# A recurrent convolution and a 13x13 depthwise convolution: three loads moved to ScalarE's queue, epsilon given as a bias, dummy matmuls resized, and one small VectorE step moved to a later row

## The chip, the cores and the metric

One core of a Trainium2 chip. TensorE (PE) multiplies matrices; VectorE (DVE), ScalarE (ACT) and GpSimd (POOL) work on tiles in the core's memory; SyncE (SP), ACT and POOL issue DMA transfers. The metric is the device time of one execution in microseconds (us), lower is better. Times that are called "at 8.52" count from the first instruction of the profiled execution.

## The reference

Two layers over x of shape (16, 96, 16, 16), all in float32. The first is a row LSTM. A masked 1x3 convolution makes four gates of 48 features from x, and each of the 16 image rows adds a 1x3 convolution of the hidden row above it:

```
h = conv(x, w_i2s * mask_i2s)            # 192 gate channels, shuffled
def step(carry, h_row):
    _h, c = carry
    s = conv(_h, w1) + h_row
    o, f, i, g = split(sigmoid(s), 4)
    c = f * c + i * g
    _h = o * tanh(c)
x = x + conv1x1(out_h, w_skip * mask_skip) + b_skip
```

The second is a sum of seven depthwise convolutions (13x13, 5x5, twice 7x7, three 3x3 with dilations up to 5), each with its own batch norm:

```
inv = gamma * rsqrt(var + 1e-5)
out = sum over branches of dwconv(x) * inv + (beta - mean * inv)
```

Since all is linear, the seven kernels with their `inv` fold into one 13x13 kernel per channel, and the seven shifts into one bias per channel.

## The kernel before, in words

The 16 images are two streams of 8, and each stream's row is a tile of 128 pixels. In the recurrence PE makes the gates of a row by three matmuls into one bank: the centre taps with part of the left ones (`conv_a`, masked by `mi`), the part that needs the hidden row (`conv_l`, `wg[:, 1]`), and the right-hand taps (`conv_r`, `wg[:, 2]`). ACT takes the sigmoid (`gates`) and the tanh, DVE does `products`, `state` and `hidden`, PE transposes the new h (`transpose_h`), ACT copies it back for the next row (`h_out`). The two streams alternate, and `skip` and `residual` of the row before fill in. Each engine's program is written out in order, with semaphores between them; nothing is scheduled by a planner.

Ahead of the loop stand the loads. SP issues the centre taps, the first x, both outer taps in one load, and the other x groups. POOL issues the batch norm's four vectors (`bnv`), the identity, the skip weights, the depthwise weights (`wd`) and `picks`. ACT issues the mask. PE runs dummy matmuls on zeros (`keep_warm`) before the first gates and, at the end of the recurrence, while DVE turns y around (`turn`), ahead of the depthwise part.

Beside the loop POOL prepares the second layer. `inv` comes from DVE and ACT (variance plus epsilon, square root, reciprocal); POOL corrects it by one Newton step, makes `shift`, folds the seven kernels into `folded`, copies that to `parted`, and then clears one half of the Toeplitz tile `toep` by four memsets of 32 partitions each (`pool.memset(toep[32 * q:32 * (q + 1), :, 1 - q % 2], 0.0)`). SP sends `parted` out to a table and reads it back into the other half of `toep`. DVE sums `shift` to `bias` and spreads it to `bias_of` with `picks`; in the kernel before it does so in the recurrence, after row 2. PE needs `bias_of` only behind row 15, and the matmuls of the depthwise part need `toep`.

Of the kernel before, what the change touches and what calls it, by code (L numbers as in the profile page):

```python
# [31 lines left out]
ACT = mybir.ActivationFunctionType  # L32
ALU = mybir.AluOpType

B, C, H, W = 16, 96, 16, 16
FEAT, GROUPS = 48, 3
GATES = 4 * FEAT
EPS = 1e-5
# [36 lines left out]
NB = len(KERNELS)  # L75

X_GROUPS = ((0, 1), (1, 2), (2, 4), (4, 8), (8, 16))
WARM = 256
WARM_HEAD = 3
WARM_HOP = 14  # L80


def build(nc, x_a, x_r, w_gates, mask_in, w_skip, identity, w_dw, bn, pick, table, out):
    with ExitStack() as ctx:
        def sb(name, shape):
            return ctx.enter_context(nc.sbuf_tensor(name, shape, F32))
# [4 lines left out]
        def sem(name):  # L91
            return ctx.enter_context(nc.semaphore(name))

        def sems(name, n):
# [20 lines left out]
        bnv = sb("bnv", [C, 4, NB])  # L115
        var_eps, root = sb("var_eps", [C, NB]), sb("root", [C, NB])
        inv = sb("inv", [C, NB])
        shift = sb("shift", [C, NB])
        table_loader = sb("table_loader", [1, 1])
        bias = sb("bias", [C, 1])  # L120
# [18 lines left out]


        x_first, x_loaded = sem("x_first"), sems("x_loaded", len(X_GROUPS))
        centre_loaded, gates_loaded, mask_loaded, weights_dw, bn_loaded, skip_loaded, ident_loaded, picks_loaded = (
            sem(n) for n in ("centre_loaded", "gates_loaded", "mask_loaded", "weights_dw", "bn_loaded", "skip_loaded",
                             "ident_loaded", "picks_loaded"))
        cleared, zeroed = sem("cleared"), sem("zeroed")
        masked_in, masked_skip = sem("masked_in"), sem("masked_skip")
# [10 lines left out]
        y_turned = sem("y_turned")  # L157
        pool_prep = sem("pool_prep")
        inverse_ready, shift_ready = sem("inverse_ready"), sem("shift_ready")
        var_ready, root_ready = sem("var_ready"), sem("root_ready")  # L160
        bias_summed, bias_picked, bias_spread, bias_ready = (
            sem(n) for n in ("bias_summed", "bias_picked", "bias_spread", "bias_ready"))
        folded_ready, table_stored, toep_loaded = sem("folded_ready"), sem("table_stored"), sem("toep_loaded")
# [6 lines left out]
        @block.sync  # L170
        def _(sp):
            def load_x(n, loaded):
                lo, hi = X_GROUPS[n]
                sp.dma_start(xa[:, lo:hi].rearrange("c t s n -> c (t s n)"), x_a[:, lo:hi].rearrange(
                    "c t n -> c (t n)")).then_inc(loaded, 16)
                sp.dma_start(xr[0:MID, lo:hi].rearrange("c t s n -> c (t s n)"), x_r[:, lo:hi].rearrange(
                    "c t n -> c (t n)")).then_inc(x_loaded[n], 16)

            sp.dma_start(wg[:, 0, :], w_gates[:, 0, :]).then_inc(centre_loaded, 16)
            load_x(0, x_first)  # L180
            sp.dma_start(wg[:, 1:, :], w_gates[:, 1:, :]).then_inc(gates_loaded, 16)
            for n in range(1, len(X_GROUPS)):
                load_x(n, x_loaded[n])


            sp.wait_ge(folded_ready, 2)
            sp.dma_start(table, parted[:, :, :, :, :].rearrange("c x r o e -> c (x r o e)")).then_inc(table_stored, 16)
            sp.wait_ge(table_stored, 16)
            for q in range(QUADS):
                for xp in range(2):  # L190
                    p = 32 * q + H * xp
                    sp.dma_start(toep[p:p + H, :, q % 2], bass.AP(
                        table.tensor, (2 * q * CPQ + xp) * TABLE,
                        [[PITCH, H], [2 * TABLE, CPQ], [1, WINDOW]])).then_inc(toep_loaded, 16)

            for lo, hi in STORES:
                sp.wait_ge(act_evacuated, hi)
                sp.wait_ge(dve_evacuated, hi)
                sp.dma_start(out[:, lo:hi].rearrange("p g n -> p (g n)"),
                             o_rows[:, lo:hi].rearrange("p g h n -> p (g h n)")).then_inc(stored, 16)  # L200
            sp.wait_ge(stored, 16 * len(STORES))

        @block.gpsimd
        def _(pool):
            pool.dma_start(bnv[:, :, :], bn).then_inc(bn_loaded, 16)
            pool.dma_start(ident[:, :], identity).then_inc(ident_loaded, 16)
            pool.dma_start(wk[:, :, :], w_skip).then_inc(skip_loaded, 16)
            pool.dma_start(wd[:, :], w_dw).then_inc(weights_dw, 16)
            pool.dma_start(picks[:, :], pick).then_inc(picks_loaded, 16)
            done = [0]  # L210

            def step(ins):

                done[0] += 1
                ins.then_inc(pool_prep, 1)
                pool.wait_ge(pool_prep, done[0])


            gamma, beta, mean = (bnv[:, n, :] for n in range(3))
            pool.memset(parted[:, :, :, :, :], 0.0)  # L220
            step(pool.memset(folded[:, :, :], 0.0))
            pool.wait_ge(inverse_ready, 1)

            step(nc.gpsimd.tensor_tensor(shift[:, :], inv[:, :], inv[:, :], ALU.mult))
            step(nc.gpsimd.tensor_tensor(shift[:, :], shift[:, :], var_eps[:, :], ALU.mult))
            step(nc.gpsimd.tensor_scalar(shift[:, :], shift[:, :], -0.5, 1.5, ALU.mult, ALU.add))
            step(nc.gpsimd.tensor_tensor(inv[:, :], inv[:, :], shift[:, :], ALU.mult))
            step(nc.gpsimd.tensor_tensor(inv[:, :], inv[:, :], gamma, ALU.mult))
            step(nc.gpsimd.tensor_tensor(shift[:, :], mean, inv[:, :], ALU.mult))
            nc.gpsimd.tensor_tensor(shift[:, :], beta, shift[:, :], ALU.subtract).then_inc(shift_ready, 1)  # L230
            pool.wait_ge(weights_dw, 16)

            parts = []
            for n, (k, d) in enumerate(KERNELS):
                lo = K // 2 - d * (k // 2)
                parts.append((folded[:, lo:lo + 1 + d * (k - 1):d, 1 + lo:2 + lo + d * (k - 1):d],
                              wd[:, START[n]:START[n + 1]].rearrange("c (a b) -> c a b", a=k)))
                step(nc.gpsimd.tensor_scalar(parts[n][1 if n else 0], parts[n][1], inv[:, n:n + 1], None, ALU.mult))
            for n in range(1, NB):
                step(nc.gpsimd.tensor_tensor(parts[n][0], parts[n][0], parts[n][1], ALU.add))  # L240
            for xp in range(2):
                nc.gpsimd.tensor_copy(
                    parted[:, xp, ABOVE:ABOVE + K].rearrange("c r o e -> c r e o"),
                    folded[:, :, xp:xp + PITCH].rearrange("c r (e o) -> c r e o", o=2)).then_inc(folded_ready, 1)


            pool.wait_ge(folded_ready, 2)
            for q in range(QUADS):
                if q:
                    pool.wait_ge(toep_padded, q)  # L250
                pool.memset(toep[32 * q:32 * (q + 1), :, 1 - q % 2], 0.0).then_inc(toep_padded, 1)  # L251

        @block.scalar
        def _(act):
            act.dma_start(mi[:, :], mask_in).then_inc(mask_loaded, 16)
            act.wait_ge(var_ready, 1)
            nc.scalar.activation(root[:, :], var_eps[:, :], ACT.Sqrt).then_inc(root_ready, 1)

            act.wait_ge(zeroed, 1)
            nc.scalar.activation(table_loader[:, :], zeros[0:1, 0:1], ACT.Sigmoid)  # L260
# [41 lines left out]
        @block.vector  # L302
        def _(dve):
            nc.vector.memset(zeros[:, :], 0.0).then_inc(zeroed, 1)  # L304

            nc.vector.memset(xr[MID:KH, 0, :, :], 0.0)
            nc.vector.memset(xr[MID:KH, 1:, :, SHIFTED:], 0.0)
# [2 lines left out]
                nc.vector.memset(h[s][:, 0:ONE], 0.0)  # L310
                last = nc.vector.memset(h[s][:, ONE:MID], 1.0)
            last.then_inc(cleared, 1)
            var = bnv[:, 3, :]

            dve.wait_ge(centre_loaded, 16)
            dve.wait_ge(mask_loaded, 16)
            nc.vector.tensor_tensor(wg[:, 0, :], wg[:, 0, :], mi[:, :], ALU.mult).then_inc(masked_in, 1)
            dve.wait_ge(bn_loaded, 16)
            nc.vector.tensor_scalar(var_eps[:, :], var, EPS, None, ALU.add).then_inc(var_ready, 1)
            dve.wait_ge(root_ready, 1)  # L320
            nc.vector.reciprocal(inv[:, :], root[:, :]).then_inc(inverse_ready, 1)
            dve.wait_ge(skip_loaded, 16)
# [36 lines left out]
            for t in range(1, H):  # L359
                for s in range(STREAMS):  # L360
                    products(s, t)
                    state(s, t)
                    residual(s, t - 1)
                    hidden(s, t)
                if t == 2:
                    dve.wait_ge(shift_ready, 1)
                    nc.vector.reduce_sum(bias[:, :], shift[:, :], axis=mybir.AxisListType.X).then_inc(bias_summed, 1)
                    dve.wait_ge(picks_loaded, 16)
                    dve.wait_ge(bias_summed, 1)
                    nc.vector.tensor_scalar(bias_of[:, :], picks[:, 0:NB_OUT], bias[:, :], None, ALU.mult).then_inc(  # L370
                        bias_picked, 1)
# [11 lines left out]
        def _(pe):  # L383
# [33 lines left out]
            for s in range(STREAMS):  # L417
                conv_a(s, 0)
            pe.wait_ge(x_loaded[0], 16)
            pe.wait_ge(gates_loaded, 16)  # L420
            for s in range(STREAMS):
                conv_r(s, 0)
            pe.wait_ge(ident_loaded, 16)
            pe.wait_ge(masked_skip, 1)

# [119 lines left out]
```

## Time and profile before

| what | value |
|---|---|
| three runs | 92.09, 92.17, 98.08 us; median 92.17 |
| the profiled execution | 92.25 us, of which the span from first to last instruction is 90.4 us |
| busy, share of the span | PE 82.8 us (92%), DVE 45.6 (50%), ACT 41.2 (46%), POOL 29.1 (32%) |
| mean granted TensorE clock | 0.981 of 2.4 GHz |

The profile names instructions by engine, line and tile. A releaser in square brackets behind a row says how long the engine stood idle before it and what ended that. The share of busy time is a mean over stages: the start with the loads (to 8.5 us), the recurrence (to about 60), the turn of y (to 67.6) and the depthwise part.

### The profile page before, as it was taken

The page shows a single profiled execution, that of the slowest core. Times are in us where ns is not written, and L with a number is a line of the kernel's source. Part 1 is how long each engine was busy: PE and PEld are TensorE (multiplying, and loading weights), DVE is VectorE, ACT ScalarE, POOL GpSimd, SP SyncE. Part 2 cuts the span into 40 slices and gives each one's busy share as a digit, 9 for nine tenths or more (in the row PEclk, how much of TensorE's full clock was granted, in tenths as well). Part 3 has the DMA queues.
Part 4 walks back from the last instruction along what each step waited for, and adds up shares of the span by engine and source line. Part 5 has one row for each costly group of instructions (what it writes and reads, how often), then busy time and mean ns, then how long its engine had stood idle before and what let it go on. Part 6 is the DMA issues. An engine that isn't in the chain of part 4 may idle for free.

```text
span 90.4 us, 2470 instructions
## 1 busy us (share of the span) xinstructions
PE 82.8 (92%) x1024; PEld 70.8 (78%) x1024; DVE 45.6 (50%) x157; ACT 41.2 (46%) x143; POOL 29.1 (32%) x37
## 2 busy tenths in 40 slices
PE   4973999989999999999999999979969999999980
PEld 3652897778787887878888787768849999999970
DVE  4125147686566565665747566599981113122120
ACT  4064447567575775757667575720001113122120
POOL 5958779999999940000000000000000000000000
PEclk9999579999999999999999999999999999999999
DMA  1899999818999999999400000000000033033041
GB/s 29 245 278 228 282 232 330 216 45 134 111 106 121 128 123 103 115 123 127 47 0 0 0 0 0 0 0 7 0 0 0 7 116 116 7 123 123 6 171 62
DMA packets 6074, 8.73 MB, mean 97 GB/s; under 512 B 544, under 2 KB 4656, under 8 KB 5872
## 3 DMA queue, kind: packets, MB, share of 16 engines
q1 hardware_dynamic: 5728, 8.11, 50.1%
q0 software_dynamic: 192, 0.37, 1.7%
q8 instruction: 8, 0.13, 0.7%
q10 hardware_dynamic: 144, 0.10, 0.3%
q14 instruction: 2, 0.02, 0.1%
HBM read 6.66 MB, written 1.92 MB: 95 GB/s over the span
## 4 chain that ended last, share of the span: by engine, by line
PE 73%; DVE 13%; DMA 4%; ACT 4%; issue 2%; DVEq 0%; POOLq 0%
PE p_gates L389 13%; PE p_gates L385 10%; PE p_gates L392 10%; DVE y L352 8%; PE p_skip L404 7%; PE p_hT L398 7%; PE p_dw L467 6%; PE p_gates L467 6%; PE p_skip L467 6%; PE p_hT L467 5%; DMA bnv<-in_bn 4%; PE p_hT L399 4%; ACT L260 1%; DVE bias_of L370 1%; DVE h L338 1%
## 5 line engine op out<-in xcount | busy, mean ns | idle before, releaser
L251 POOL MEMSET toep<- 32x5376 f32 x4 | 18.3, 4572 | 0.2
L328 DVE TENSOR_TENSOR prod<-cell 128x96 f32<-128x96 f32 x32 | 8.5, 267 | 18.0 <-ACT cell L265 18.0
L389 PE MATMUL p_gates<-wg,hT 112*128 112x192 f32 x60 | 17.3, 371 | 0.0
L265 ACT ACTIVATE cell<-p_gates 128x192 f32<-128x192 f32 x32 | 10.5, 329 | 14.4 <-PE p_gates L392 14.4
L385 PE MATMUL p_gates<-wg,xa 128*128 128x192 f32 x64 | 16.7, 347 | 0.0
L392 PE MATMUL p_gates<-wg,xr 112*128 112x192 f32 x64 | 15.9, 333 | 0.6 <-DMA wg<-in_w_gates 0.6
L404 PE MATMUL p_skip<-hT,wk 112*128 112x128 f32 x64 | 12.8, 282 | 0.3 <-ACT hT L275 0.2
L392 PEld LDWEIGHTS p_gates<-wg,xr 112*128 112x128 f32 x64 | 11.3, 193 | 1.1 <-DMA xr<-in_x_r 1.1
L398 PE MATMUL p_hT<-ident,h 128*112 128x128 f32 x32 | 10.2, 320 | 2.0 <-DVE h L338 2.0
L344 DVE TENSOR_TENSOR y_rows<-p_skip,xa 128x128 f32<-128x128 f32 x32 | 11.9, 372 | 0.0
L389 PEld LDWEIGHTS p_gates<-wg,hT 112*128 112x128 f32 x60 | 9.5, 197 | 3.1 <-ACT hT L275 0.3
L467 PE MATMUL p_dw<-y,toep 64*64 64x112 f32 (+3 forms) x168 | 10.6, 279 | 0.8 <-DVE y L352 0.8
L467 PEld LDWEIGHTS p_dw<-y,toep 64*64 64x64 f32 x168 | 10.3, 210 | 1.1 <-issue 1.1
L467 PE MATMUL p_hT<-y,toep 64*64 64x112 f32 (+3 forms) x168 | 11.0, 279 | 0.0
L385 PEld LDWEIGHTS p_gates<-wg,xa 128*128 128x128 f32 x64 | 10.5, 203 | 0.5 <-DMA xa<-in_x_a 0.5
L404 PEld LDWEIGHTS p_skip<-hT,wk 112*128 112x128 f32 x64 | 9.9, 195 | 0.9 <-ACT hT L275 0.6
L467 PE MATMUL p_gates<-y,toep 64*64 64x112 f32 (+3 forms) x168 | 10.5, 278 | 0.0
L467 PEld LDWEIGHTS p_hT<-y,toep 64*64 64x64 f32 x168 | 10.5, 209 | 0.0
L398 PEld LDWEIGHTS p_hT<-ident,h 128*112 128x112 f32 x32 | 4.3, 134 | 7.8 <-DVE h L338 5.3
L467 PEld LDWEIGHTS p_gates<-y,toep 64*64 64x64 f32 x168 | 10.3, 210 | 0.0
L410 PE MATMUL p_dw<-zeros 128*128 128x256 f32 x34 | 9.1, 429 | 1.2 <-DVE zeros L304 1.2
L275 ACT COPY hT<-p_hT 112x128 f32<-112x128 f32 x32 | 8.5, 265 | 2.0 <-PE p_hT L399 1.7
(57 smaller groups left out, 93.6 us busy)
## 6 DMA issues: line engine op xcount, KB each, us to landing
toep<-table SPq DMA_DIRECT2D x8, 336.0 KB, 15.1
out<-o_rows SPq DMA_DIRECT2D x5, 256.0 KB, 2.1
xa<-in_x_a SPq DMA_DIRECT2D x1, 1024.0 KB, 11.2
xa<-in_x_a SPq DMA_DIRECT2D x1, 512.0 KB, 6.7
xr<-in_x_r SPq DMA_DIRECT2D x1, 512.0 KB, 12.2
table<-parted SPq DMA_DIRECT2D x1, 336.0 KB, 5.5
xa<-in_x_a SPq DMA_DIRECT2D x2, 128.0 KB, 3.1
xa<-in_x_a SPq DMA_DIRECT2D x1, 256.0 KB, 5.0
```

Of the source, the lines that this page charges most:

```text
L251: pool.memset(toep[32 * q:32 * (q + 1), :, 1 - q % 2], 0.0).then_inc(toep_padded, 1)
L265: nc.scalar.activation(cell[s][:, FEAT:], p_gates[s][:, 0:GATES], ACT.Sigmoid).then_inc(acted[s], 1)
L275: nc.scalar.copy(hT[s][:, :], p_hT[s][0:KH, 0:PIX]).then_inc(h_left_centre[s], 1)
L328: nc.vector.tensor_tensor(prod[s][:, :], cell[s][:, 2 * FEAT:4 * FEAT], cell[s][:, 0:2 * FEAT], ALU.mult).then_inc(multiplied[s], 1)
L344: nc.vector.tensor_tensor(y_rows[:, s, :, :, :, t].rearrange("c x b p -> c x p b"), p_skip[s][:, 0:PIX].rearrange("c (x p b) -> c x p b", ...
L385: nc.tensor.matmul(p_gates[s][:, 0:GATES], xa[:, t, s], wg[:, 0, :], start=True, stop=False)
L389: nc.tensor.matmul(p_gates[s][:, 0:GATES], hT[s][:, :], wg[0:KH, 1, :], start=False, stop=False)
L392: nc.tensor.matmul(p_gates[s][:, 0:GATES], xr[:, t, s], wg[0:KH, 2, :], start=False, stop=True).then_inc(gates_ready[s], 1)
L398: nc.tensor.transpose(p_hT[s][0:KH, 0:PIX], h[s][:, :], ident[:, :])
L404: nc.tensor.matmul(p_skip[s][:, 0:PIX], wk[:, 0, :], hT[s][:, :], start=True, stop=True).then_inc(skip_ready[s], 1)
L410: nc.tensor.matmul(p_dw[0][:, 0:WARM], zeros[:, 0:128], zeros[:, :], start=True, stop=True)
L467: last = nc.tensor.matmul(p_out[g % SETS][half][64 * k:64 * (k + 1), cols].rearrange("p (s n) -> p s n", s=STREAMS)[:, :, to * BS:(to + wi ...
```

## The change

The load of `bnv` moves from POOL's queue to the front of ACT's. The mask follows it there, and the right taps `wg[:, 2]` follow the mask; SP's load of both outer taps becomes a load of the left ones, with a semaphore of its own. ACT's square root reads the variance itself and adds epsilon as a bias from a small tile `eps` that DVE fills; `var_eps`, which POOL's correction reads, is now computed by POOL. The dummy matmuls have 192 columns instead of 256: four calls at the head instead of three, two new ones behind the first row's gates, and 18 instead of 14 at the end of the recurrence. DVE's sum and spread of the bias move from behind row 2 to behind row 6 (`BIAS_ROW`).

```diff
-WARM = 256
-WARM_HEAD = 3
-WARM_HOP = 14
+BIAS_ROW = 6
+WARM = 192
+WARM_HEAD = 4
+WARM_FIRST = 2
+WARM_HOP = 18
...
+        eps = sb("eps", [C, 1])
...
-            sp.dma_start(wg[:, 1:, :], w_gates[:, 1:, :]).then_inc(gates_loaded, 16)
+            sp.dma_start(wg[:, 1, :], w_gates[:, 1, :]).then_inc(left_loaded, 16)
...
         def _(pool):
-            pool.dma_start(bnv[:, :, :], bn).then_inc(bn_loaded, 16)
             pool.dma_start(ident[:, :], identity).then_inc(ident_loaded, 16)
...
             step(pool.memset(folded[:, :, :], 0.0))
+            pool.wait_ge(bn_loaded, 16)
+            step(nc.gpsimd.tensor_scalar(var_eps[:, :], bnv[:, 3, :], EPS, None, ALU.add))
             pool.wait_ge(inverse_ready, 1)
...
         def _(act):
+            act.dma_start(bnv[:, :, :], bn).then_inc(bn_loaded, 16)
             act.dma_start(mi[:, :], mask_in).then_inc(mask_loaded, 16)
-            act.wait_ge(var_ready, 1)
-            nc.scalar.activation(root[:, :], var_eps[:, :], ACT.Sqrt).then_inc(root_ready, 1)
+            act.dma_start(wg[:, 2, :], w_gates[:, 2, :]).then_inc(right_loaded, 16)
+            act.wait_ge(eps_set, 1)
+            act.wait_ge(bn_loaded, 16)
+            nc.scalar.activation(root[:, :], bnv[:, 3, :], ACT.Sqrt, bias=eps[:, :]).then_inc(root_ready, 1)
...
             nc.vector.memset(zeros[:, :], 0.0).then_inc(zeroed, 1)
+            nc.vector.memset(eps[:, :], EPS).then_inc(eps_set, 1)
...
-            dve.wait_ge(bn_loaded, 16)
-            nc.vector.tensor_scalar(var_eps[:, :], var, EPS, None, ALU.add).then_inc(var_ready, 1)
...
-                if t == 2:
+                if t == BIAS_ROW:
...
-            pe.wait_ge(gates_loaded, 16)
+            pe.wait_ge(right_loaded, 16)
             for s in range(STREAMS):
                 conv_r(s, 0)
+            keep_warm(WARM_FIRST)
+            pe.wait_ge(left_loaded, 16)
             pe.wait_ge(ident_loaded, 16)
```

On ACT, from the start of its program to the first sigmoid of the recurrence (`cell`), before:

```order
L255 DMA mi<-in_mask_in 128x192
L257 ACT_TABLE_LOAD
L257 ACTIVATE root<-var_eps 96x7 [waits var_ready]
L260 ACT_TABLE_LOAD
L260 ACTIVATE table_loader<-zeros 1x1 [waits zeroed]
L265 ACTIVATE cell<-p_gates 128x192 [waits gates_ready0,cleared]
```

and now:

```order
L259 DMA bnv<-in_bn 96x28
L260 DMA mi<-in_mask_in 128x192
L261 DMA wg<-in_w_gates 128x192
L264 ACT_TABLE_LOAD [waits bn_loaded]
L264 ACTIVATE root<-bnv,eps 96x7 [waits eps_set]
L267 ACT_TABLE_LOAD
L267 ACTIVATE table_loader<-zeros 1x1 [waits zeroed]
L272 ACTIVATE cell<-p_gates 128x192 [waits gates_ready0,cleared]
```

Two loads more are issued ahead, and of the root's two waits the one for `bnv` now stands ahead of the root's table load, which waited for nothing before.

On PE, from the dummy matmuls at the head (`p_dw<-zeros`) to the first transpose of h, now:

```order
L414 MATMUL p_dw<-zeros 128x192 [waits zeroed]
L414 MATMUL p_dw<-zeros 128x192 x3
L389 MATMUL p_gates<-wg,xa 128x192 [waits masked_in,cleared,x_first]
L389 MATMUL p_gates<-wg,xa 128x192
L396 MATMUL p_gates<-wg,xr 128x192 [waits right_loaded,x_loaded0]
L396 MATMUL p_gates<-wg,xr 128x192
L414 MATMUL p_dw<-zeros 128x192 x2
L402 MATMUL p_hT<-ident,h 112x128 [waits x_loaded1,masked_skip,h_ready0,ident_loaded,left_loaded]
```

The two dummy calls stand between the first gates and the wait for the first h; before, nothing stood there, and the gates waited for one load of both outer taps.

## Rows read from the trace of the kernel before

**Rows 1.** The chain that ended last, share of the span by engine.

```profile
PE 73%; DVE 13%; DMA 4%; ACT 4%; issue 2%; DVEq 0%; POOLq 0%
```

**Rows 2.** Stretches: us, each engine's busy time (instructions), granted clock, DMA share, GB/s.

```profile
core 0: us, PE busy (x) PEld busy (x) DVE busy (x) ACT busy (x) POOL busy (x), PEclk, DMA share, GB/s
5.75:9.00 3.25, 1.37 (x8) 1.08 (x8) 1.49 (x7) 2.03 (x6) 2.47 (x9) 1.00 1.07 225
...
9.25:12.50 3.25, 3.22 (x11) 3.07 (x12) 1.31 (x5) 1.58 (x6) 2.56 (x9) 0.50 1.04 252
12.75:16.00 3.25, 3.25 (x22) 2.72 (x21) 1.74 (x8) 2.07 (x8) 3.04 (x5) 1.00 1.04 308
```

**Rows 3.** Timeline of PE's start: start, duration, engine, line, tiles [idle before, releaser].

```profile
1.20 2.93 PE L410 MATMUL p_dw<-zeros 128*128 128x256 f32 x6 [1.20 <-DVE zeros L304]
...
3.95 1.62 PE L385 MATMUL p_gates<-wg,xa 128*128 128x192 f32 x4
...
6.19 0.89 PE L392 MATMUL p_gates<-wg,xr 112*128 112x192 f32 x4 [0.62 <-DMA wg<-in_w_gates]
...
8.52 0.29 PE L398 MATMUL p_hT<-ident,h 128*112 128x128 f32 x1 [1.44 <-DVE h L338]
...
13.03 0.27 PE L398 MATMUL p_hT<-ident,h 128*112 128x128 f32 x1
```

**Rows 4.** Timeline of VectorE and ScalarE at the start.

```profile
5.15 0.17 DVE L319 TENSOR_SCALAR var_eps<-bnv 96x7 f32<-96x7 f32 x1 [1.35 <-DMA bnv<-in_bn]
...
5.58 1.28 ACT L260 ACT_TABLE_LOAD   x1
...
6.98 0.30 ACT L265 ACTIVATE cell<-p_gates 128x192 f32<-128x192 f32 x1
```

**Rows 5.** DMA: two issues from the timeline, then KB each and us to landing.

```profile
0.75 0.40 ACTq L255 DMA_DIRECT2D mi<-in_mask_in  x1
...
3.32 0.47 SPq L176 DMA_DIRECT2D xr<-in_x_r  x1
...
xr<-in_x_r SPq DMA_DIRECT2D x2, 64.0 KB, 4.4
...
wd<-in_w_dw POOLq DMA_DIRECT2D x1, 119.6 KB, 4.6
...
mi<-in_mask_in ACTq DMA_DIRECT2D x1, 96.0 KB, 2.6
...
bnv<-in_bn POOLq DMA_DIRECT2D x1, 10.5 KB, 3.9
```

**Rows 6.** Timeline of POOL, from the issue of wd to the memsets of toep.

```profile
3.08 0.53 POOL L208 DMA_DIRECT2D wd<-in_w_dw  x1
...
5.95 0.19 POOL L224 TENSOR_TENSOR shift<-inv 96x7 f32<-96x7 f32 x1 [0.77 <-DVE inv L321]
...
7.92 0.72 POOL L238 TENSOR_SCALAR folded<-wd,inv 96x169 f32<-96x169 f32 x1
...
14.27 4.57 POOL L251 MEMSET toep<- 32x5376 f32 x1
...
23.53 9.20 POOL L251 MEMSET toep<- 32x5376 f32 x2
```

**Rows 7.** Timeline of VectorE: bias_of, and stream 1's h of row 6.

```profile
17.98 0.90 DVE L370 TENSOR_SCALAR bias_of<-picks,bias 96x24 f32<-96x24 f32 x1
...
30.62 0.21 DVE L338 TENSOR_TENSOR h<-cell,tanh_c 128x48 f32<-128x48 f32 x1
```

**Rows 8.** Timeline of PE: transposes behind rows 3, 6 (stream 1) and 7.

```profile
19.81 0.29 PE L398 MATMUL p_hT<-ident,h 128*112 128x128 f32 x1 [0.25 <-DVE h L338]
...
30.89 0.32 PE L398 MATMUL p_hT<-ident,h 128*112 128x128 f32 x1
...
32.58 0.29 PE L398 MATMUL p_hT<-ident,h 128*112 128x128 f32 x1
```

**Rows 9.** Timeline of PE between the recurrence and the depthwise part.

```profile
60.65 6.21 PE L410 MATMUL p_dw<-zeros 128*128 128x256 f32 x28
...
67.63 0.38 PE L467 MATMUL p_dw<-y,toep 64*64 64x128 f32 x2 [0.78 <-DVE y L352]
```

More of the change, by code:

```diff
@@ L141, in build @@
         x_first, x_loaded = sem("x_first"), sems("x_loaded", len(X_GROUPS))
-        centre_loaded, gates_loaded, mask_loaded, weights_dw, bn_loaded, skip_loaded, ident_loaded, picks_loaded = (
-            sem(n) for n in ("centre_loaded", "gates_loaded", "mask_loaded", "weights_dw", "bn_loaded", "skip_loaded",
+        centre_loaded, right_loaded, left_loaded, mask_loaded, weights_dw, bn_loaded, skip_loaded, ident_loaded, picks_loaded = (
+            sem(n) for n in ("centre_loaded", "right_loaded", "left_loaded", "mask_loaded", "weights_dw", "bn_loaded", "skip_loaded",
                              "ident_loaded", "picks_loaded"))
@@ L159, in build @@
         inverse_ready, shift_ready = sem("inverse_ready"), sem("shift_ready")
-        var_ready, root_ready = sem("var_ready"), sem("root_ready")
+        eps_set, root_ready = sem("eps_set"), sem("root_ready")
         bias_summed, bias_picked, bias_spread, bias_ready = (
@@ L312, in _ @@
             last.then_inc(cleared, 1)
-            var = bnv[:, 3, :]
             dve.wait_ge(centre_loaded, 16)
```

## The prediction

> **What bounds the kernel now.** Read first the shares of the chain that ended last: PE holds 73% of it [rows 1]. So the middle of the kernel, 16 recurrence rows for two streams, runs at TensorE's pace: from the transposes of stream 0's fourth row at 19.81 to those of its eighth at 32.58 are four rows, 3.19 us each [rows 8]. What PE loses in that loop the kernel loses, except where PE waits anyway.
>
> Read second the busy time by stretch, for the clock [rows 2]. From 5.75 to 9.00 us the granted clock is 1.00 (2.4 GHz), and PE works 1.37 us of 3.25. From 9.25 to 12.50 it is 0.50 (1.2 GHz), with PE working all the time, and after 12.75 it is 1.00 again. Ahead of the fall PE stood still twice: from the end of the first centre matmuls (3.95 + 1.62 = 5.57) to 6.19, and from 7.08 to 8.52 [rows 3]. Price of the slow stretch: the first recurrence row takes 13.03 - 8.52 = 4.51 us instead of 3.19, so 1.3 us; were PE the only limit, the stretch of about 3.4 us at half speed would cost 1.7.
>
> Read third the work ahead of 8.52. The chain passes through the load of bn, var_eps at 5.15, the root, the sigmoid's table load (5.58, 1.28 us) and the first sigmoid at 6.98 [rows 4]. The gates that it reads come from the matmuls at 6.19, which waited for the load of both outer taps [rows 3].
>
> Read last the one VectorE instruction that the diff moves to a later row: bias_of, 96x24 elements, took 0.90 us from 17.98 to 18.88 [rows 7]. A VectorE tensor_scalar on 96x7 took 0.17 [rows 4]. At that time GpSimd cleared the first quarter of toep, from 14.27 to 14.27 + 4.57 = 18.84 [rows 6]. The slow instruction ended 0.04 us after the clearing did. I read the 0.90 as a wait for the end of that memset.
>
> **The change part by part.**
>
> *bn, mask and right taps on ACT's queue.* bn took 3.9 us from POOL's queue; mi, the first load on ACT's, was issued at 0.75 and took 2.6 [rows 5]. As ACT's first, bn should land by 0.75 + 2.6 = 3.4, or some tenths sooner, as it has a ninth of the bytes: 3.1 to 3.4. But the wait for bn now stands ahead of the square root's table load, which before ran at the start. So 1.28 for that load, 0.2 root, 1.28 sigmoid load, 0.2 dummy sigmoid: ACT is free at 6.1 to 6.4, and behind this wait stand all of ACT's gates. That is still 0.6 to 0.9 ahead of 6.98. The mask is issued one issue, 0.4, later, which moves the first centre matmuls from 3.95 to about 4.3; with 1.62 they end near 5.9, and that hides most of what the right taps gain. First sigmoid near 6.4, first h of stream 0 some 0.5 us earlier. The transposes at 8.52 also wait for the second x group: its xr part is issued on SP at 3.32 and such a load takes a median of 4.4 us [rows 5], so 7.7 or later. SP's load of the taps ahead of it is halved, which brings that forward by some tenths at most; the left taps alone, now waited for behind the dummies, landed by 6.19 even with the right ones. I take 0.2 us gained at 8.52, bounds -0.2 and +0.8.
>
> *Epsilon as bias.* One 0.17 us instruction leaves VectorE, one like it joins POOL ahead of the correction of inv, where POOL waited 0.77 us [rows 6]: nothing on the path, and if the cover were gone, 0.4 us on POOL.
>
> *Dummy matmuls.* Head: 3 x 256 and 4 x 192 columns are both 768, so no change. Behind the first gates, two calls add 384 columns: half of the head's 2.93 us at the slow clock [rows 3], about 0.7 at the full one. PE stands idle there for 1.44, so they cost nothing themselves. They raise PE's work in the stretch before 9 us from 1.37 to about 2.0. After 1.37 the clock fell; no row shows what follows on 2.0. If the clock stays up, 1.3 us are gained by 13.03. At the hop, 14 x 256 = 3584 columns become 18 x 192 = 3456: 6.21 us becomes 6.0, and PE's idle time ahead of 67.63 grows from 0.78 to 1.0 [rows 9]. Free, unless the clock falls there.
>
> *bias_of from row 2 to row 6.* Leaving row 2 returns what it cost: from 13.03 to 19.81 are 6.78 us for two rows that should take 6.38, so 0.4 [rows 3, 8]. Up to row 6 the gains could add up to 0.2 + 1.3 + 0.4 = 1.9 us. The new place is behind h of stream 1 in row 6, which starts at 30.62 before, so bias_of would start about 31.0 in the old schedule and 29.1 in the new one. The third and fourth memsets run from 23.53 to 32.73, the fourth from about 28.1 [rows 6, 7]. POOL itself gets earlier: its wd load is issued one issue, 0.53, earlier than 3.08, takes 4.6 and lands about 7.1 [rows 5, 6]; the correction of inv starts about 5.2 instead of 5.95 and takes 7.92 - 5.95 = 1.97. So the folding starts 7.1 to 7.5 instead of 7.92, and the fourth memset ends 0.4 to 0.8 earlier, at 32.1 (31.9 to 32.3), having begun about 27.5. bias_of meets it in the middle whichever gains arrive: 29.1 lies inside, and so does 31.0.
>
> Lower bound of the price: 0.90 as in row 2, if it is a fixed cost; net 0.4, as there. Upper bound: the wait to the end, 32.15 - 29.1 = 3.0. I take the upper, since the 0.90 ended with the memset to 0.04 us. Then the restart is fixed by POOL, and the 1.9 us gained ahead of it are waited away. Last time the next transposes came 19.81 - 18.88 = 0.93 after bias_of's end; now 32.2 + 0.93 = 33.1 to 33.2, against 32.58 before [rows 8]. That is **+0.6 us** (0.3 to 0.8).
>
> The Trainium skill bears on this choice ("SBUF — State Buffer", Who interferes with whom): VectorE and GpSimd share one pair of ports, an exclusive lock held for the whole instruction, and a tensor_scalar that runs in a two-port mode takes it. By that rule the wait is the whole rest of the memset; by the single row taken as a fixed cost the sum would be 92.25 - 1.9 + 0.4 = 90.8. The row's end agrees with the rule.
>
> *The clock in that wait.* PE works on after the transposes of stream 1's row 6 (30.89 before, about 29.0 now) for half a row, 1.6 us, and then stands still from 30.6 to 33.1, 2.5 us in one piece. Before, it stood still for 0.62 and 1.44 with 0.89 us of work between, and the clock fell. So I expect another fall as PE resumes. Price: the loop is PE's own there, so between the 1.3 of the first slow stretch and 1.7; I take **+1.5**.
>
> **Sum.** The profiled execution took 92.25 us with a span of 90.4; the median of the runs is 92.17, 0.08 less. 92.25 + 0.6 + 1.5 = 94.35, less 0.08: 94.3 us. Its own range is 93.7 to 94.8.
>
> **Rivals.**
>
> 1. The wait is there, the clock holds: 92.25 + 0.6 = 92.85, about 92.8. For it: one idle piece, with a busy loop on either side; and if the clock falls at 9 us as before, the loop reaches row 6 about 1.3 us later, the idle piece is only 1.2 us, and the restart is the same. Against it: 2.5 us is more than the two idle pieces of the start together. Chance 0.28.
>
> 2. Other side, faster: bias_of does not wait. Its place is VectorE behind row 6, its price is then what is gained, and it decides from the point at which bias_of starts within 0.5 us of a memset's end (of the 0.90 in row 2 only 0.4 reached the path), or at which GpSimd's memset does not block it. Then 92.25 - 0.2 - 1.3 - 0.4 = 90.35, with the clock falling at 9 us as before 91.65. For it: one sample alone of the wait. Against it: the end of the third memset, about 27.5, is 1.6 us ahead of bias_of, and the fourth's is 3 us behind it; no bound of the terms above closes that. Chance 0.15.
>
> 3. The clock falls once more in the hop, where the idle time grows to 1.0: another 1.7 at most, so 94.5 to 96.0. Against it: it held with 0.78. Chance 0.07.
>
> **Numbers.** The forecast has 0.50. The range from 91.5 to 95.2 holds the forecast, rival 1, the slower end of rival 2 and the lower part of rival 3: about 8 in 10. A measurement of this kernel tells about 2% from no change, which is 90.3 and 94.0. Slower: four fifths of the forecast and nearly all of rival 3, 0.46. Faster: most of rival 2, 0.12. Within: the rest, 0.42.
>
> **What would show it.** bias_of lasts about 3 us and ends with the fourth memset, near 32.1; the next transposes of stream 0 start near 33.1; the granted clock is 0.50 for some 3 us after them. At the start: ACT's first table load begins behind bn's landing, at 3.1 to 3.4; the first sigmoid is near 6.4; the first transposes are near 8.3; the clock after 9 us is 1.00. The forecast is wrong if bias_of takes under 1 us, if POOL's memsets end over 1 us from 32.1, or if the clock holds through the wait. It is wrong in the gains if the first transposes move by more than 0.8 us, though that moves the total only when bias_of does not wait.

## The result

The changed kernel takes **92.76 us** (median of 5, 92.56 to 92.79); the kernel before took 92.17 in the same runs. The ratio is 1.0062, with a 95% interval from 1.0044 to 1.0080: slower by 0.6%, well inside 2%. (The ratios here leave out executions that took over 1.5% longer than the fastest of the same kernel, among them those of about 98 us of the kernel before.) The forecast was 94.3. What happened is rival 1, the wait without a fall of the clock, for which the prediction had worked out 92.85. The profiled execution of the changed kernel took 92.79 us with a span of 91.0; its mean granted clock is 0.997, against 0.981 before.

The chain that ended last, of the changed kernel, by engine and then by line, answers to [rows 1]:

```profile
PE 76%; DVE 14%; DMA 3%; ACT 2%; issue 1%; ACTq 0%; DVEq 0%
PE p_gates L393 12%; PE p_gates L389 12%; PE p_gates L396 11%; DVE y L356 8%; PE p_dw L473 8%; PE p_skip L408 7%; PE p_hT L402 7%; PE p_skip L473 6%; PE p_gates L473 5%; PE p_hT L473 4%; PE p_hT L403 3%; DMA mi<-in_mask_in 3%; DVE bias_of L374 3%; PE p_dw L414 1%; DVE y_rows L348 1%
```

One VectorE instruction on 96x24 elements, `bias_of`, now holds 3% of the chain. Where it stands is shown by the timeline of VectorE, with the GpSimd memset beside it and the first PE instruction behind it (start, duration, engine, line, tiles, and in brackets the idle time before it and what ended that); compare [rows 6 to 8]:

```profile
27.48 4.57 POOL L255 MEMSET toep<- 32x5376 f32 x1
...
29.21 0.21 DVE L342 TENSOR_TENSOR h<-cell,tanh_c 128x48 f32<-128x48 f32 x1
29.34 0.15 DVE L371 TENSOR_REDUCE bias<-shift 96x1 f32<-96x7 f32 x1
...
29.60 2.49 DVE L374 TENSOR_SCALAR bias_of<-picks,bias 96x24 f32<-96x24 f32 x1
30.00 2.09 DVE L332 TENSOR_TENSOR prod<-cell 128x96 f32<-128x96 f32 x1
...
30.70 0.49 PE L396 MATMUL p_gates<-wg,xr 112*128 112x192 f32 x2
...
32.15 0.21 DVE L337 TENSOR_TENSOR cell<-prod 128x48 f32<-128x48 f32 x1
...
33.02 0.29 PE L402 MATMUL p_hT<-ident,h 128*112 128x128 f32 x1 [1.84 <-DVE h L342]
```

The fourth memset ends at 27.48 + 4.57 = 32.05, `bias_of` at 29.60 + 2.49 = 32.09. The product of the next row is queued behind it; its 2.09 us are the same wait seen a second time, since it ends at 32.09 as well. While the memset runs, h at 29.21 takes 0.21 us, no more than elsewhere, the product before that 0.26 (at 28.40), and the reduction 0.15: of the VectorE instructions beside this memset, `bias_of` alone is held. PE's last gate matmuls before it ran from 30.70 for 0.49, so PE stood still for 1.84 us.

The clock around the wait (busy time by stretch; columns as in [rows 2]):

```profile
27.00:31.00 4.00, 4.00 (x26) 3.23 (x24) 3.21 (x11) 2.45 (x10) 3.94 (x2) 1.00 1.15 121
31.00:33.00 2.00, 0.18 (x2) 0.01 (x1) 1.79 (x5) 0.57 (x2) 1.06 (x1) 1.00 1.18 113
33.00:36.00 3.00, 2.98 (x20) 2.60 (x20) 1.90 (x8) 1.84 (x7) 0.00 (x0) 1.00 1.16 112
```

PE worked 0.18 of the 2.00 us in the middle, and the granted clock is 1.00 before, in and behind it. The forecast's fall did not come.

The start, from the timeline of the changed kernel, against [rows 3, 4 and 6]:

```profile
3.08 1.28 ACT L264 ACT_TABLE_LOAD   x1 [3.08 <-DMA bnv<-in_bn]
...
4.22 0.36 DVE L323 TENSOR_TENSOR wg<-wg,mi 128x192 f32<-128x192 f32 x1 [2.10 <-DMA mi<-in_mask_in]
...
4.72 1.62 PE L389 MATMUL p_gates<-wg,xa 128*128 128x192 f32 x4 [0.67 <-DVE wg L323]
...
5.13 0.20 POOL L228 TENSOR_TENSOR shift<-inv 96x7 f32<-96x7 f32 x1
...
5.98 0.20 ACT L267 ACTIVATE table_loader<-zeros 1x1 f32<-1x1 f32 x1
...
6.14 1.49 PE L396 MATMUL p_gates<-wg,xr 112*128 112x192 f32 x4
...
7.08 0.33 ACT L272 ACTIVATE cell<-p_gates 128x192 f32<-128x192 f32 x1 [0.90 <-PE p_gates L396]
...
7.17 0.72 POOL L242 TENSOR_SCALAR folded<-wd,inv 96x169 f32<-96x169 f32 x1
...
7.42 1.38 PE L414 MATMUL p_dw<-zeros 128*128 128x192 f32 x4
...
8.63 0.27 PE L402 MATMUL p_hT<-ident,h 128*112 128x128 f32 x1
```

The table load does wait for `bnv`, until 3.08, and ACT is free at 5.98 + 0.20 = 6.18; before, it went on to its first sigmoid at 6.98. But PE's centre matmuls start at 4.72 instead of 3.95 and the right taps' at 6.14 instead of 6.19, with the durations of the half clock (1.49 us, where [rows 3] have 0.89). So ACT now waits 0.90 us for PE, and the first transposes start at 8.63, which is 0.1 us later than before. What did get earlier is POOL: its folding starts at 7.17 instead of 7.92. From 8.63 on the clock stays at 1.00, where it was 0.50 before.

### The profile page after: what moved, and what is told of

The parts are those of the page before. It is cut to its first block, busy times and chain, and to the rows that moved or that the text cites. A ratio compares the mean times of both kernels' runs of the same rounds, so it can differ in the third digit from the quotient of the medians.

```text
span 91.0 us, 2502 instructions
## 1 busy us (share of the span) xinstructions
PE 83.0 (91%) x1038; PEld 72.5 (80%) x1038; DVE 46.9 (52%) x157; ACT 41.6 (46%) x143; POOL 29.0 (32%) x37
## 4 chain that ended last, share of the span: by engine, by line
PE 76%; DVE 14%; DMA 3%; ACT 2%; issue 1%; ACTq 0%; DVEq 0%
PE p_gates L393 12%; PE p_gates L389 12%; PE p_gates L396 11%; DVE y L356 8%; PE p_dw L473 8%; PE p_skip L408 7%; PE p_hT L402 7%; PE p_skip L473 6%; PE p_gates L473 5%; PE p_hT L473 4%; PE p_hT L403 3%; DMA mi<-in_mask_in 3%; DVE bias_of L374 3%; PE p_dw L414 1%; DVE y_rows L348 1%
## 5 line engine op out<-in xcount | busy, mean ns | idle before, releaser
L332 DVE TENSOR_TENSOR prod<-cell 128x96 f32<-128x96 f32 x32 | 10.1, 316 | 16.6 <-ACT cell L272 16.4
L393 PE MATMUL p_gates<-wg,hT 112*128 112x192 f32 x60 | 16.8, 362 | 0.0
L408 PE MATMUL p_skip<-hT,wk 112*128 112x128 f32 x64 | 12.6, 277 | 0.3 <-ACT hT L282 0.2
L393 PEld LDWEIGHTS p_gates<-wg,hT 112*128 112x128 f32 x60 | 8.9, 188 | 3.2 <-ACT hT L282 0.3
L414 PE MATMUL p_dw<-zeros 128*128 128x192 f32 x48 | 10.3, 377 | 1.1 <-DVE zeros L311 1.1
L473 PE MATMUL p_hT<-y,toep 64*64 64x112 f32 (+3 forms) x168 | 11.2, 280 | 0.0
L414 PEld LDWEIGHTS p_dw<-zeros 128*128 128x128 f32 x48 | 9.5, 226 | 1.1 <-DVE zeros L311 1.1
```

What stands on the lines that cost most here:

```text
L332: nc.vector.tensor_tensor(prod[s][:, :], cell[s][:, 2 * FEAT:4 * FEAT], cell[s][:, 0:2 * FEAT], ALU.mult).then_inc(multiplied[s], 1)
L393: nc.tensor.matmul(p_gates[s][:, 0:GATES], hT[s][:, :], wg[0:KH, 1, :], start=False, stop=False)
L408: nc.tensor.matmul(p_skip[s][:, 0:PIX], wk[:, 0, :], hT[s][:, :], start=True, stop=True).then_inc(skip_ready[s], 1)
L414: nc.tensor.matmul(p_dw[0][:, 0:WARM], zeros[:, 0:128], zeros[:, :], start=True, stop=True)
L473: last = nc.tensor.matmul(p_out[g % SETS][half][64 * k:64 * (k + 1), cols].rearrange("p (s n) -> p s n", s=STREAMS)[:, :, to * BS:(to + wi ...
```

## The experiments

Three things were open. **Theory** (W in the expectations): `bias_of` waits for the GpSimd memset instruction that is running when it comes up; the end of that memset, not the start of the kernel, fixes when the loop goes on. **Rival** (F): it is slow for another reason, of its own or from its place, or it waits for all the clearing. **The clock:** whether it falls in such a wait is decided by the wait's length, or not. Besides that, what the start's edits are worth when nothing is waited for.

### The row that bias_of stands behind

Three kernels move one number of the changed kernel (10, 2 and 4), two do so in the kernel before.

```diff
-BIAS_ROW = 6
+BIAS_ROW = 10
```

> The changed kernel with bias_of behind row 10 instead of row 6, nothing else. Theory W (bias_of waits for the end of the GpSimd memset that runs when it starts, and the restart hangs on that end): the four memsets end at 32.1, row 10 ends near 40, so bias_of takes under 0.3 us and nothing is lost. In the changed kernel stream 1's h of row 6 ends at 29.42 and the memset at 32.06; 0.75 of that is idle time of VectorE anyway, so 1.9 us come back: 92.76 - 1.9 = 90.9 us. Theory F (the length is bias_of's own, or comes from something other than the memset): bias_of takes about 2.5 us wherever it stands, and the time stays at 92.8.

Measured: 91.41 us (90.36 to 92.62, 10 executions), ratio to the kernel before 0.9883 [0.9843, 0.9923]. The wait is gone, and 1.35 us come back by the medians, 1.65 by the ratios, of the 1.9 expected; in the execution that was profiled, the slowest of the ten, the loop started late (first transposes at 9.47, against 8.63).

> The changed kernel with bias_of back behind row 2, nothing else. Theory W: bias_of would start at 29.60 - 4 x 3.18 = 16.9 and the first memset ends at 13.60 + 4.57 = 18.2, so it takes 1.3 us, of which 0.7 reach the path: 92.76 - 1.9 + 0.7 = 91.6 us. Theory F with 0.90 us of its own at this row: net 0.3 to 0.4, so 91.2; with 2.5 us of its own: 92.8.

Measured: 91.63 (91.43 to 91.86, 9 executions), ratio 0.9924 [0.9899, 0.9949]: the change without its move of `bias_of` is faster than the kernel before, and its time is the 91.6 that was expected.

> The changed kernel with bias_of behind row 4, nothing else. Theory W: it would start at 29.60 - 2 x 3.18 = 23.2, 0.4 us after the third memset began (22.86), and that one ends at 27.43: bias_of takes 4.2 us, 3.6 reach the path instead of 1.9, and PE idles 3.5 us: 94.5 us if the clock holds, 96.0 if it falls. A start of row 4 half a microsecond earlier would meet the end of the second memset instead and cost next to nothing: 91.0. Theory F: 92.8.

Measured: 94.35 with a mean granted clock of 0.996, 96.09 and 96.16 with 0.982, 97.14 with 0.964. Both of the named cases occurred, and a longer one.

`bias_of` in the timelines of these three kernels, behind row 10, row 2 and row 4, and row 2's first memset:

```profile
44.02 0.23 DVE L374 TENSOR_SCALAR bias_of<-picks,bias 96x24 f32<-96x24 f32 x1
```

```profile
13.56 4.57 POOL L255 MEMSET toep<- 32x5376 f32 x1
...
16.93 1.23 DVE L374 TENSOR_SCALAR bias_of<-picks,bias 96x24 f32<-96x24 f32 x1
```

```profile
23.48 4.05 DVE L374 TENSOR_SCALAR bias_of<-picks,bias 96x24 f32<-96x24 f32 x1
```

The same instruction takes 0.23, 1.23 and 4.05 us, and 2.49 behind row 6. Behind row 10 all clearing is over. Behind row 2 it ends at 18.16, and the first memset at 13.56 + 4.57 = 18.13. Behind row 4 it came up 0.55 us after the third memset had begun (22.93) and ended at 27.53, where that memset ended (27.50). So the price is the rest of one memset, whatever that is at the moment.

Row 2 shows a second thing. There the loop is held as well, to 18.13 here and to 18.84 in the kernel before [rows 6]. That is 0.71 us earlier, and the ratio of 0.9924 is 0.7 us of 92.3. Both these kernels are held by POOL, and that the two numbers agree says that POOL's earlier start is what reaches their end.

The same move in the kernel before, which has `t == 2` where the changed kernel has `t == BIAS_ROW`:

```diff
-                if t == 2:
+                if t == 6:
```

> The kernel before with bias_of behind row 6, nothing else: one part of the change alone. Theory W: bias_of would start about 30.6 and the fourth memset ends at 32.74, so it waits 2.1 us, of which 1.5 reach the path, while 0.35 come back from row 2: 93.3 us, slower than the kernel before and than the changed one, whose memsets end 0.68 earlier. Theory F: 92.2.

Measured: 93.38 (93.11 to 93.55), ratio 1.0112 [1.0061, 1.0163]; `bias_of` took 2.05 us, from 30.52 to 32.57, and the fourth memset ran from 27.96 for 4.57, to 32.53. The move by itself costs 1.1%, and the other edits take half of it back.

And to row 10 (`t == 10`):

> The kernel before with bias_of behind row 10 instead of row 2, nothing else. Theory W: no memset runs by then, bias_of takes about 0.23 us, and what its wait of 0.90 us cost the path, 0.3 to 0.4, comes back: 91.8 us. Theory F: no change, 92.2.

Measured: 92.61 (91.74 to 93.26, 10 executions), ratio 1.0004 [0.9954, 1.0055]. The median missed. The four executions whose mean clock is 0.981, as in the profile before, are at 91.74 to 91.91, which was the expectation; five with 1.000 are at 92.5 to 93.3, one with 0.963 at 93.06. That is inconclusive on the median. It would fit a loop that nothing holds, whose end then shows every difference of the start from one execution to the next; none of the slower six was profiled, so this isn't shown.

### The memset cut in four

```diff
-                pool.memset(toep[32 * q:32 * (q + 1), :, 1 - q % 2], 0.0).then_inc(toep_padded, 1)
+                for lo in range(0, CPQ, CPQ // 4):
+                    cleared_part = pool.memset(toep[32 * q:32 * (q + 1), lo:lo + CPQ // 4, 1 - q % 2], 0.0)
+                cleared_part.then_inc(toep_padded, 1)
```

> The changed kernel, bias_of still behind row 6, with each of GpSimd's four memsets of toep cut into four of 6 channels each (about 1.15 us apiece, 16 in all), the same memory cleared. Theory W: bias_of waits at most for the short memset that runs, 0 to 1.2 us, so at most 0.4 reach the path and 1.5 to 1.9 come back: 90.9 to 91.3 us. Rival (VectorE waits until GpSimd has finished all its clearing, or has a moment free of any memset): bias_of still ends near 32.1 and the time stays at 92.8.

Measured: 91.49 (91.23 to 92.57, 10 executions), ratio 0.9926 [0.9886, 0.9967]. That is 0.2 above the range of theory W, and 1.3 below the rival's 92.8. The timelines of GpSimd (the last four pieces, and the third of them by itself) and VectorE of this kernel, `bias_of` still behind row 6:

```profile
27.70 4.72 POOL L256 MEMSET toep<- 32x1344 f32 x4
...
30.02 1.21 POOL L256 MEMSET toep<- 32x1344 f32 x1
```

```profile
30.02 1.25 DVE L376 TENSOR_SCALAR bias_of<-picks,bias 96x24 f32<-96x24 f32 x1
```

The clearing goes on to 32.42, but `bias_of` ends at 31.27, 0.04 us behind the third of the four last pieces, which ran from 30.02 for 1.21, to 31.23. It waits for the instruction that is running, not for the clearing; the rival falls. It came up at 30.02, as that piece began, so here it met a whole one: cutting bounds the wait and doesn't end it.

### A later memset: price of the wait and the clock

A memset of a tile that nothing uses is put ahead of the four, so that they end later. Two lengths:

```diff
+        spare = sb("spare", [32, 2240])
...
+            pool.memset(spare[:, :], 0.0)
```

> The changed kernel with one more GpSimd memset (32 x 2240, of a tile that nobody reads, about 1.9 us) ahead of the four of toep, so that the fourth ends near 34.0 instead of 32.1; bias_of still behind row 6. Theory W: bias_of takes 2.5 + 1.9 = 4.4 us and everything behind it moves by 1.9. It also asks what the clock does: PE stands idle for 1.84 + 1.9 = 3.7 us instead of 1.84. If an idle piece of that length lets the granted clock fall (what the prediction assumed of 2.5 us), 92.76 + 1.9 + 1.5 = 96.2 us and a stretch at 0.50 behind the wait; if the clock holds, 94.7 us and 1.00 throughout. Theory F: 92.8.

Measured: 94.49 in an execution with mean granted clock 1.000, 95.98 with 0.980, 96.62 with 0.964, 96.98 with 0.963. The one of 96.62 was profiled. GpSimd began its clearing there, with the spare tile, at 14.22, so `bias_of` ends at 34.62 and not near 34.0. The timelines of VectorE and of PE (at the start, and behind the wait), and stretches:

```profile
31.66 2.96 DVE L376 TENSOR_SCALAR bias_of<-picks,bias 96x24 f32<-96x24 f32 x1
```

```profile
9.47 0.29 PE L404 MATMUL p_hT<-ident,h 128*112 128x128 f32 x1 [2.75 <-DMA xr<-in_x_r]
...
35.55 0.43 PE L404 MATMUL p_hT<-ident,h 128*112 128x128 f32 x1 [2.31 <-DVE h L344]
```

```profile
11.30:14.50 3.20, 3.20 (x14) 3.05 (x13) 1.22 (x5) 1.45 (x6) 2.60 (x10) 0.50 1.02 311
...
31.50:35.00 3.50, 1.74 (x11) 1.30 (x10) 3.33 (x5) 0.91 (x4) 3.08 (x1) 1.00 1.18 117
35.25:38.50 3.25, 2.95 (x11) 2.83 (x12) 1.20 (x5) 1.02 (x4) 0.00 (x0) 0.50 1.14 110
```

Here the clock does what the forecast had said: PE stands still for 2.31 us (3.7 had been expected; the loop came late), and behind it the granted clock is 0.50; the transpose that takes 0.29 elsewhere takes 0.43. There was another slow stretch, from about 11.2. It too has an idle piece ahead of it, the 2.75 us up to 9.47, but PE first ran for 1.7 us at the full clock (0.29 for the transpose). The two falls show in the mean clock of 0.964; an execution with one fall, such as that of the kernel before, has 0.981.

> As the long delay, with a GpSimd memset of 32 x 896 ahead of the four of toep: the fourth ends near 32.9, bias_of behind row 6 takes 3.3 us, and PE stands idle for 1.84 + 0.8 = 2.6 us, what the prediction had assumed for the changed kernel. If 2.5 us of idleness let the clock fall, as the prediction had it: 92.76 + 0.8 + 1.5 = 95.0 us and a stretch at 0.50 behind the wait. If the clock holds there as in the changed kernel: 93.5 us.

The spare tile has 896 elements a partition instead of 2240. Measured: 93.45 and 93.47 with mean clocks of 1.000 and 0.998, 95.00 and 95.07 with 0.982 and 0.981. Both numbers that were named occurred, twice each, in four executions of one kernel. That the fall of the slower two stood behind the wait is inferred, from the time and the mean clock of one fall: a fall ahead of the wait would have been waited away. The one of 93.45 was profiled:

```profile
33.68 0.29 PE L404 MATMUL p_hT<-ident,h 128*112 128x128 f32 x1 [1.76 <-DVE h L344]
```

Its wait on PE was 1.76 us, since its start was slow, and the clock held. So the size of a fall was right, 1.5 to 1.6 us between the pairs, and so is the price of the wait: 94.49 and 93.45, in executions without a recorded fall, are near the 94.7 and 93.5 that were expected of the wait alone. Whether the clock falls is not a property of the kernel. In the profiled executions it held behind 1.76 and 1.84 us of idleness and fell behind 2.31 and, in the kernel with `bias_of` behind row 4, 3.31:

```profile
28.37 0.32 PE L402 MATMUL p_hT<-ident,h 128*112 128x128 f32 x1 [3.31 <-DVE h L342]
...
30.26 0.42 PE L402 MATMUL p_hT<-ident,h 128*112 128x128 f32 x1
```

There, too, the transposes right behind the idle piece still took 0.32 us, and those 1.9 us later 0.42. So in these executions the fall came with the end of the idle piece or up to 1.7 us of work later. The order of the lengths would suit a rule by length. But the loop reaches the wait sooner or later from one execution to the next, so the idle time of the executions without a profile isn't known. Length alone stays open as the reason.

### What the start is worth when nothing waits

All four carry `BIAS_ROW = 10`, so the kernel to set them against is that of row 10, 91.41.

```diff
-WARM_FIRST = 2
+WARM_FIRST = 0
```

> The changed kernel with bias_of behind row 10 and without the two dummy calls behind the first gates (0 instead of 2). Theory of the prediction: without them PE stands idle ahead of the first transposes and the granted clock falls behind them for some 3.4 us, as in the kernel before: 1.3 us more than with them, 92.7 instead of 91.4 us, and a stretch at 0.50 behind 8.5 us. Rival (the start is slow anyway and the two calls change nothing): 91.4.

Measured: 92.83 (92.04 to 93.67, 12 executions), ratio 1.0032 [0.9991, 1.0072]. The timeline of PE:

```profile
6.04 1.49 PE L396 MATMUL p_gates<-wg,xr 112*128 112x192 f32 x4
8.60 0.43 PE L402 MATMUL p_hT<-ident,h 128*112 128x128 f32 x1 [1.07 <-DVE h L342]
...
12.54 0.60 PE L393 MATMUL p_gates<-wg,hT 112*128 112x192 f32 x2
12.98 0.49 PE L396 MATMUL p_gates<-wg,xr 112*128 112x192 f32 x2
```

The first transposes take 0.43 us, the half clock, and the loop starts slow. The two dummy calls behind the gates are worth 1.4 us here (92.83 against 91.41), near the 1.3 of the prediction. But the way is another one. In the kernel before, the clock was full at 6.19 (0.89 for the right taps) and then fell; here the same matmuls take 1.49, and the half clock's durations last from the first matmul to about 12.6. In this execution the clock did not fall, it rose late, and 9 of the 12 executions have a mean clock of 1.000, without a recorded fall.

```diff
-            act.dma_start(bnv[:, :, :], bn).then_inc(bn_loaded, 16)
             act.dma_start(mi[:, :], mask_in).then_inc(mask_loaded, 16)
+            act.dma_start(bnv[:, :, :], bn).then_inc(bn_loaded, 16)
```

> The changed kernel with bias_of behind row 10 and the mask first on ACT's queue again, ahead of bn; nothing else. In the changed kernel the first centre matmuls start at 4.72 instead of 3.95, since the mask lands 0.8 later. Theory: with the mask first they start near 4.0 again, the right-hand matmuls follow when the right taps and x land (5.2 to 5.7) instead of at 6.14, and up to 0.5 us is gained at the first transposes: 0.3 to 0.5 us less than the same kernel with bn first (91.4). Rival: the second x group, which lands at 8.16, or the slow clock of the start takes it back, and it is the same.

Measured: 91.57 (90.86 to 92.57, 4 executions), ratio 0.9893 [0.9809, 0.9977]: no gain to be seen, though four executions can't exclude one of 0.3 us. PE in the one that was profiled, and then from issue to landing (KB, us) the load of the right taps, here and in the changed kernel:

```profile
4.08 1.62 PE L389 MATMUL p_gates<-wg,xa 128*128 128x192 f32 x4
...
6.85 1.62 PE L396 MATMUL p_gates<-wg,xr 112*128 112x192 f32 x4 [1.15 <-DMA wg<-in_w_gates]
```

```profile
wg<-in_w_gates ACTq DMA_DIRECT2D x1, 96.0 KB, 5.1
```

```profile
wg<-in_w_gates ACTq DMA_DIRECT2D x1, 96.0 KB, 3.0
```

The centre matmuls start at 4.08, as meant, and then PE waits 1.15 us for the taps. Their load is the third on ACT's queue in both kernels and took 5.1 us here, against 3.0. Whether the order of the first two does that, or this execution alone, isn't shown.

```diff
-WARM_HEAD = 4
+WARM_HEAD = 5
```

> The changed kernel with bias_of behind row 10 and five dummy calls at the head instead of four. In the changed kernel PE stands idle from 4.05 to 4.72, as the mask lands later, and the clock is at half speed until 8.55; with row 10 alone it rose as late as 11.7 in the profiled execution, and the ten runs spread from 90.4 to 92.6. Theory: the fifth call (0.66 us at half speed) fills that gap, the clock rises earlier, and the time comes near the lowest of those ten: 90.4 to 90.9 us, with less spread. Rival: the time of the rise does not hang on that gap, or the fifth call only delays the first gates: 91.4 or up to 0.3 more.

Measured: **90.85** (90.77 to 91.24, 6 executions), ratio 0.9844 [0.9805, 0.9884]. With `bias_of` behind row 10 and the fifth call together, this version beats both kernels: the interval lies below that of the changed kernel, 1.0044 to 1.0080, as well. Against row 10 alone (0.9843 to 0.9923) the intervals overlap, so what the fifth call adds to the time is not shown.

> As with five head calls, with six: PE's head runs until about 5.4, past the mask, so the first centre matmuls start 0.6 later. Theory: the clock rises at least as early as with five, and the delay is partly hidden by the loads that land at 5.2 (x) and 8.2 (second x group): 90.6 to 91.2 us. Rival: the delay reaches the end in full: 0.6 more than with five.

One more call, `WARM_HEAD = 6`: 90.99 (90.76 to 91.18, 6 executions), ratio 0.9843 [0.9804, 0.9883], the same as with five. PE of the kernel with five head calls:

```profile
1.13 3.57 PE L414 MATMUL p_dw<-zeros 128*128 128x192 f32 x10 [1.13 <-DVE zeros L311]
4.65 0.89 PE L389 MATMUL p_gates<-wg,xa 128*128 128x192 f32 x4
...
8.65 0.29 PE L402 MATMUL p_hT<-ident,h 128*112 128x128 f32 x1 [1.50 <-DMA xr<-in_x_r]
```

The head's dummies now reach to the mask's landing; the centre matmuls follow at the full clock (0.89 instead of 1.62). That the fifth call did this isn't shown by one execution: in the long delay, with four calls, the centre matmuls took 0.89 as well, from 4.53. The transposes start no earlier, at 8.65: they wait for the second x group, which the prediction had named as the next limit. With five or six calls the executions lie within 0.5 us of each other; with four they spread over 2.3, or over 1.3 without the slowest of the ten.

## Why the prediction was wrong

**bias_of waits for the memset, to its end: right.** The prediction took it from one row, 0.90 us that ended 0.04 behind a memset [rows 6, 7]. Rows 2, 4 and 6 and the cut memset bear it out, each ending within 0.04 us of the end of one memset, and behind row 10, with none running, it took 0.23 us. It forecast an end near 32.1; it was 32.09. By the Trainium skill's rule ("SBUF — State Buffer", Who interferes with whom), an instruction that takes the shared pair of ports blocks the other engine for the whole instruction; the trace agrees, with 2.49 us behind row 6. The runs show the wait and what ends it; they do not show the ports. The same section has it that a tensor_tensor does not contend with a GpSimd instruction that only writes; the trace agrees, with h in 0.21 us beside the memset.

**The restart is fixed by POOL, and the gains ahead of it are waited away: right.** Next transposes forecast at 33.1 to 33.2, found at 33.02; 92.85 forecast for the wait without a fall, found 92.76. POOL's folding came 0.75 us earlier (0.4 to 0.8 forecast). That the end hung on POOL shows also in the spread: 92.56 to 92.79 here, 90.36 to 92.62 with `bias_of` behind row 10.

**"The clock in that wait", +1.5: the step that failed.** The clock held in all five executions (mean granted clock 0.997 to 1.000). The price of a fall was sized right, as the kernel with the short spare memset shows (93.45 against 95.0), but it didn't come. Two errors lie in the step. The idle piece was forecast from 30.6 to 33.1, 2.5 us; it was 1.84, from 31.19 to 33.02, mostly because the loop reached it 0.5 later than forecast (1.4 us of gains ahead of it, not 1.9). And one fall in one execution [rows 2, 3] was read as a rule for another place, though the kernel before itself reads a mean clock of 1.000 in 11 of 35 of its executions of 91.9 to 93.4 us beside the experiments. Why the clock held here stays open: the short delay met both outcomes in one kernel. So rival 1, with its 0.28, should have stood level with the forecast or ahead of it.

**The start: partly wrong, without weight.** ACT free at 6.1 to 6.4 was right (6.18), and so was the clock after 9 us (1.00, where it was 0.50 before). Wrong were the first sigmoid (7.08, not 6.4) and the first transposes (8.63, not 8.3, though inside the bounds of the term). The reason is the mask: its delay was costed at one issue, 0.4 us, and the centre matmuls started 0.8 later than before. In this execution PE also ran at the half clock until about 8.5, so the right taps' matmuls took 1.49. Of the 1.9 us that the gains could add up to, 1.4 reached row 6: stream 1's h stands at 29.21 against 30.62. None of it reached the end, because of the wait.

**The rest.** The hop's clock held, as the forecast had it: the granted clock is 1.00 from 60 to 67 us, and PE's idle time ahead of the depthwise part is 0.96 (1.0 forecast). Rival 2, no wait, is what the kernel would do with `bias_of` elsewhere. It gave 90.35, where row 10 has 91.41, 1.06 more. It had counted on a start that gains; the start gained nothing in the profiled execution and varies between executions. How much of the 1.06 that makes was not measured.

## What to carry to other kernels

A VectorE instruction that takes several times its usual duration and ends where a GpSimd instruction ends is probably waiting for it: put it where GpSimd is done, or cut GpSimd's instruction. A gain ahead of a point that another engine fixes is worth nothing until that point is moved, so look for the engine that fixes the restart before adding gains up. A fall of the clock that one profiled execution shows is one outcome; give the other its own chance, and look at several executions' mean clocks before either is called a property of the kernel.

## What the runs showed of the hardware

- Where TensorE's clock rises at the start differs between executions and is not in step with the dummy work ahead of it. Among kernels whose programs are the same up to the first transposes, the half clock's durations end before 4.53 (long delay), near 8.5 (changed kernel) and near 11.7 (row 10). With five head calls the centre matmuls took 0.89 us from 4.65; with six, in the execution profiled, they still took 1.49 from 5.13:

```profile
1.13 4.21 PE L414 MATMUL p_dw<-zeros 128*128 128x192 f32 x12 [1.13 <-DVE zeros L311]
5.13 1.49 PE L389 MATMUL p_gates<-wg,xa 128*128 128x192 f32 x4
```

- The granted clock reads 1.00 in the first stretches even where the matmuls' durations are those of the half level: in the changed kernel from 4 to 6 us, where the centre matmuls take 1.62 us and not 0.89, and without the two dummy calls from 11 to 12.5 us. So at the start durations tell more than that column, and a mean clock of 1.000 excludes a recorded fall, not a slow start.
- A load's landing moves as well: the mask, issued at 1.18 on ACT's queue, let VectorE start at 4.22 in one execution of the changed kernel and at 4.99 in that of row 10, where this delayed everything up to the first transposes (9.47).
